# Layernorms moved into the preceding blocks, and layer 1's coupling in pieces of 256 columns

**Trace summary.** One profiled execution on the slowest core, in us unless ns is written; L12 is line 12 of the kernel. 1 busy time (PEld: TensorE's weight loads), 2 busy tenths in 40 slices (PEclk: granted clock), 3 DMA queues, 4 the chain that ended last, 5 costly groups with the idle time before them and its releaser, 6 DMA issues. The chain is left out here.

```text
span 537.9 us, 8983 instructions; the slowest of 8 cores (534.7 to 537.9 us)
## 1 busy us (share of the span) xinstructions
PE 441.7 (82%) x2946; PEld 264.9 (49%) x2946; DVE 340.3 (63%) x936; ACT 307.7 (57%) x739; POOL 173.0 (32%) x179
## 2 busy tenths in 40 slices
PE   3939178699999999898926888699999858899993
PEld 2834133335536464555514556453666344477772
DVE  2976585565547585857543453457888134799983
ACT  4915762626343352616324465567999255699992
POOL 0002292202022050606033600151750013699950
PEclk9986577799999999999976778599999958999997
DMA  4870505800000000000002874055320002500000
GB/s 119 180 233 0 159 2 158 244 6 2 0 2 1 0 1 0 2 0 1 1 3 31 236 158 126 10 136 122 75 55 3 0 2 81 135 21 2 3 1 21
DMA packets 14598, 31.37 MB, mean 58 GB/s; under 512 B 4708, under 2 KB 8756, under 8 KB 13748
## 3 DMA queue, kind: packets, MB, share of 16 engines
q1 hardware_dynamic: 14548, 30.74, 22.5%
HBM read 28.77 MB, written 1.97 MB: 57 GB/s over the span
## 5 line engine op out<-in xcount | busy, mean ns | idle before, releaser
L1421 ACT ACTIVATE l_sc<-l_sc,l_nmax 128x512 f32<-128x512 f32 (+3 forms) x128 | 81.1, 637 | 6.4 <-DVE l_nmax L1486 6.1
L1486 DVE CUSTOM_DVE_ANT_0 l_sc<-bank,l_gb 128x512 f32<-128x512 f32 (+3 forms) x128 | 71.8, 585 | 7.5 <-PE bank L1363 6.7
L1370 PE MATMUL bank<-ident,l_sc 128*128 128x128 f32 x416 | 69.2, 280 | 5.5 <-ACT l_sc L1421 4.2
L1370 PEld LDWEIGHTS bank<-ident,l_sc 128*128 128x128 f32 x416 | 47.7, 140 | 26.9 <-ACT l_sc L1421 23.5
L1454 POOL TENSOR_TENSOR l_gb<-l_position_bias,l_gate 128x512 f32<-128x512 f32 x56 | 58.0, 1062 | 8.3 <-DVE l_nmax L1486 8.3
L667 POOL TENSOR_TENSOR l_lda_upto<-l_upto,l_lda 128x512 f32<-128x512 f32 x20 | 20.2, 1040 | 117.3 <-DVE l_lda L809 117.3
L1363 PE MATMUL bank<-k_stack,q_stack 96*128 96x512 bf16 (+3 forms) x128 | 42.6, 343 | 0.7 <-DMA k_stack<-l_parts_dram_k 0.7
L1350 DVE COPY l_PT<-bank 128x512 f32<-128x512 f32 (+3 forms) x64 | 37.6, 588 | 3.4 <-PE bank L1370 3.0
L494 PE MATMUL bank<-l_xe,l_position_bias 128*128 128x512 f32 x64 | 34.2, 668 | 0.6 <-POOL l_xe L649 0.6
L745 ACT ACTIVATE l_t<-l_g 128x512 f32<-128x512 f32 (+1 forms) x14 | 8.8, 630 | 43.9 <-DVE l_g L875 43.9
L1348 ACT ACTIVATE l_PT<-bank 128x512 f32<-128x512 f32 (+3 forms) x64 | 32.2, 503 | 0.0
(11 more groups left out here) (394 smaller groups left out, 968.7 us busy)
## 6 DMA issues: line engine op xcount, KB each, us to landing
l_position_bias<-l_bias_rows_dram SPq DMA_DIRECT2D x16, 448.0 KB, 7.2
l_position_bias<-in_w SPq DMA_DIRECT2D x2, 2048.0 KB
l_xe<-moe_pick SPq DMA_DIRECT2D x1, 2048.0 KB, 9.7
l_position_bias<-moe_coef SPq DMA_DIRECT2D x1, 2048.0 KB, 10.3
l_share<-l_share_dram SPq DMA_DIRECT2D x4, 512.0 KB, 6.8
q_stack<-l_parts_dram_q SPq DMA_DIRECT2D x2, 864.0 KB
k_stack<-l_parts_dram_k SPq DMA_DIRECT2D x6, 288.0 KB
l_parts_dram_q<-l_parts SPq DMA_DIRECT2D x6, 128.0 KB, 1.7
```

The costliest lines, as they stand in the source:

```text
L1370: last = pe.transpose(ps[TURN_BANKS[n % NTURN]][:, j * P:(j + 1) * P], sc[:, n % RING_TILES, j * P:(j + 1) * P], mem["ident"][:, :])
L1421: act.activation(sc[:, n % RING_TILES, 0:k], sc[:, n % RING_TILES, 0:k], ACT.Exp, scale=-1.0, bias=nmax[:, n:n + 1], accum_out=rsum[:, i, ...
L1486: dve.tensor_tensor_reduce(sc[:, n % RING_TILES, 0:k], mem["ps"][SCORE_BANKS[n % NBUF]][:, 0:k], b, 1.0, 3e38, ALU.add, ALU.min, nmax[:, n ...
```

**Timings so far.**

| what | value |
|---|---|
| time, median of 3 runs | 539.14 us (539.12 to 540.84) |
| the profiled execution's own time | 540.01 us |
| its span, slowest core (all cores) | 537.9 us (534.7 to 537.9) |
| granted TensorE clock, by core | 0.888 to 0.901 |
| PE busy | 441.7 us (82%) |
| DVE busy | 340.3 us (63%) |
| ACT busy | 307.7 us (57%) |
| first layernorm, first matmul to last product | 6.16 to 11.69 us |
| layer 1's block, first instruction to last addition | 290.74 to 337.53 us |
| layer 2's block, first instruction to last addition | 344.49 to 432.20 us |
| last addition of layer 3 ends; store issued | 533.34; 534.79 us |

**Computes.**

```python
def _layernorm(x, axis=-1, eps=1e-05):
    m = jnp.mean(x, axis=axis, keepdims=True)
    v = jnp.var(x, axis=axis, keepdims=True)
    return (x - m) / jnp.sqrt(v + eps)

# layer 1's f: a coupling network, three cycles
def _twist(x):
    o_r, o_i, p_r, p_i = jnp.split(x, 4, axis=-1)
    return jnp.concatenate([p_r, -p_i, -o_r, o_i], axis=-1)
gf = _global_net(x.mean(axis=1, keepdims=True), ...)
out = x
for _ in range(NUM_CYCLES):
    tf = _coupling_net(out, ...)           # four small dense layers, gelu and a final sigmoid
    combined = 0.7 * gf + 0.3 * tf
    coupling = BASE_COUPLING + adaptive_range * (combined - 0.5) * 2.0
    out = out + coupling * _twist(out)

x = L0_attn_u
xn = _layernorm(x, axis=-1)
s = _L0_attn_ref(xn, ...)                  # a recurrence over the tokens
g = _silu(_L0_ffn_ref(xn, ...))            # a mixture of eight experts
x = x + s * g
...                                        # layers 1, 2 and 3 in the same way
```

**Patch.** The block `layernorm_stage` goes. Three helpers compute a layernorm in two halves of 256 columns inside the block that produces `x`. A matrix `centre` (identity minus 1/128) gives `x` minus its mean in one matmul; it stays in PSUM, from where ScalarE squares it and VectorE multiplies it. The first layernorm has a block `first_norm`, which takes in the setting up of constants and the load of `ident`, with `x0` requested first. In layer 0 the last expert's addition moves from POOL to VectorE, and the gate, the product and the addition to `x0` go in halves. Layer 1's network and coupling go in two pieces of 256 columns, the coupling in two operations per piece (`fix` adds the constant part once per cycle), and its last `Silu` becomes a `Tanh` and one more operation per chunk. Semaphore groups of their own (`signals`) are merged into others, and layer 3 stores the output itself, in halves.

```diff
+HALVES = [slice(h * TOK // 2, (h + 1) * TOK // 2) for h in range(2)]
+def norm_on_tensor(pe, s, mem, x, banks, outs_per_half):
+    ps = mem["ps"]
+    for h, cols in enumerate(HALVES):
+        pe.wait_ge(s["x_out"], outs_per_half * (h + 1))
+        pe.matmul(ps[banks[h]][:, 0:HALF], mem["centre"][:, :], x[:, cols], start=True, stop=True).then_inc(s["n_centred"], 1)
+    for h, cols in enumerate(HALVES):
+        pe.wait_ge(s["n_squared"], h + 1)
+        pe.matmul(ps[banks[2 + h]][:, 0:HALF], mem["ones_mean"][:, :], mem["n_sq"][:, cols], start=True, stop=True).then_inc(s["n_var"], 1)
+def norm_on_scalar(act, s, mem, banks):
+    for h, cols in enumerate(HALVES):
+        act.wait_ge(s["n_centred"], h + 1)
+        act.activation(sq[:, cols], ps[banks[h]][:, 0:HALF], ACT.Square).then_inc(s["n_squared"], 1)
+    for h, cols in enumerate(HALVES):
+        act.wait_ge(s["n_var"], h + 1)
+        act.activation(rs[:, cols], ps[banks[2 + h]][:, 0:HALF], ACT.Ln, bias=mem["eps"][:, 0:1]).then_inc(s["n_ln"], 1)
+        act.wait_ge(s["n_ln"], h + 1)
+        act.activation(rs[:, cols], rs[:, cols], ACT.Exp, scale=-0.5).then_inc(s["n_rstd"], 1)
+def norm_on_vector(dve, s, mem, dst, banks):
+    for h, cols in enumerate(HALVES):
+        dve.wait_ge(s["n_rstd"], h + 1)
+        dve.tensor_tensor(dst[:, cols], mem["ps"][banks[h]][:, 0:HALF], mem["n_rs"][:, cols], ALU.mult).then_inc(s["n_out"], 1)
...
 # layer 0, the end of the recurrence
@@ PE
                 last.then_inc(s["out_mm"], 1)
+                norm_on_tensor(pe, s, mem, out["x1"], NORM_BANKS, 1)
                 pe.wait_ge(s["worst_done"], 1)
@@ ACT
-                    act.wait_ge(s["summed"], NE)
-                    act.activation(out["gate"][:, :], out["gate"][:, :], ACT.Silu).then_inc(s["gate_done"], 1)
+                    for h, cols in enumerate(HALVES):
+                        act.wait_ge(s["gated"], h + 1)
+                        act.activation(out["gate"][:, cols], out["gate"][:, cols], ACT.Silu).then_inc(s["gate_done"], 1)
                     act.preload_act_table_set("natural_log_exp_and_others")
+                norm_on_scalar(act, s, mem, NORM_BANKS)
                 t1, Yb = sweeps[LAST]["t1"], sweeps[LAST]["Yb"]
                 for j in range(2):
                     act.wait_ge(s["diff"], j + 1)
@@ DVE
+                    for cols in HALVES:
+                        dve.tensor_tensor(out["gate"][:, cols], out["gate"][:, cols], w["tmp"][(NE - 1) % 2][:, cols], ALU.add).then_inc(s["gated"], 1)
+                # product and addition to x0 in halves, ahead of the reduction to worst
...
+                norm_on_vector(dve, s, mem, out["xn"], NORM_BANKS)
 # layer 1
@@ PE and ACT: NCHK chunks of CH columns become PIECES halves
-                    pe.matmul(ps[n % NFB][0:rows[l], 0:CH], layer_w[l][:, :], src, start=True, stop=True).then_inc(s["mm"], 1)
+                    pe.matmul(ps[n % NFB][0:rows[l], 0:HALF], layer_w[l][:, :], src, start=True, stop=True).then_inc(s["mm"], 1)
...
-            layer(2, 0, range(0, NFB))
+            layer(2, 0)
             for i in range(TILES):
                 turned(i)
-            layer(2, 0, range(NFB, NCHK))
             layer(2, 1)
...
-            act.preload_act_table_set("silu_and_others")
-            for k in range(NCHK):
-                act.wait_ge(s["read"], (CYCLES - 1) * NCHK + k + 1)
-                act.activation(g[:, k, :], xn[:, CHUNKS[k]], ACT.Silu).then_inc(s["silu_done"], 1)
+            for h in range(PIECES):
+                act.wait_ge(s["read"], (CYCLES - 1) * PIECES + h + 1)
+                act.activation(g[:, 2 * h:2 * h + 2, :]..., xn[:, HALVES[h]], ACT.Tanh, scale=0.5).then_inc(s["tanh_done"], 1)
@@ DVE
+            def fix(c):
+                dve.wait_ge(s["twisted"], c + 1)
+                if c:
+                    dve.wait_ge(s["read"], c * PIECES)
+                dve.scalar_tensor_tensor(fixed[:, :], ps[TWIST_BANK][:, :], base[:, 0:1], xn[:, :], ALU.mult, ALU.add).then_inc(s["fixed_done"], 1)
             def couple(c):
-                for k in range(NCHK):
-                    dve.wait_ge(s["acted"], step(c, 3, k) + 1)
-                    dve.tensor_scalar(hid[:, k, :], hid[:, k, :], arc[:, 0:1], base[:, 0:1], ALU.mult, ALU.add).then_inc(s["cpl_done"], 1)
-                    dve.tensor_tensor(cpl[:, k % 2, :], hid[:, k, :], ps[TWIST_BANK][:, CHUNKS[k]], ALU.mult).then_inc(s["tw_done"], 1)
-                    dve.tensor_tensor(xn[:, CHUNKS[k]], xn[:, CHUNKS[k]], cpl[:, k % 2, :], ALU.add).then_inc(s["read"], 1)
+                for k in range(PIECES + 1):
+                    if k < PIECES:
+                        dve.wait_ge(s["acted"], step(c, 3, k) + 1)
+                        dve.scalar_tensor_tensor(cpl[:, k, :], hid[:, k, :], arc[:, 0:1], ps[TWIST_BANK][:, HALVES[k]], ALU.mult, ALU.mult).then_inc(s["tw_done"], 1)
+                    if k:
+                        dve.tensor_tensor(xn[:, HALVES[k - 1]], cpl[:, k - 1, :], fixed[:, HALVES[k - 1]], ALU.add).then_inc(s["read"], 1)
...
 # the ends of the blocks of layers 1 and 2: the same three calls, on their engines
+            norm_on_tensor(pe, s, mem, x, AFTER_BANKS, NCHK // 2)
+            norm_on_scalar(act, s, mem, AFTER_BANKS)
+            norm_on_vector(dve, s, mem, xb, AFTER_BANKS)
...
 # layer 3, SyncE
+                for h, cols in enumerate(HALVES):
+                    sp.wait_ge(s["x_out"], NCHK // 2 * (h + 1))
+                    sp.dma_start(out[:, cols], x[:, cols]).then_inc(s["out_stored"], 16)
 # the start
+def first_norm(nc, mem, A, x0, xn, loads, prepare_loaded):
+            sp.dma_start(x0[:, :], A["x0"]).then_inc(s["x_out"], 16)
+            sp.dma_start(mem["centre"][:, :], A["centre"]).then_inc(s["centre_loaded"], 16)
+            sp.dma_start(mem["ident"][:, :], A["ident"]).then_inc(s["ident_loaded"], 16)
+            for dst, src in loads:
+                sp.dma_start(dst, src).then_inc(prepare_loaded, 16)
...
+            norm_on_tensor(pe, s, mem, x0, BANKS, 8)
...
+            norm_on_scalar(act, s, mem, BANKS)
...
+            norm_on_vector(dve, s, mem, xn, BANKS)
```

More of the change, by code:

```diff
@@ L114, with layer0 @@
 BF16 = mybir.dt.bfloat16
-def layer0(nc, mem, A, x1, f, pb, bias_dram, prepared, later):
+def layer0(nc, mem, A, x1, xn, f, pb, bias_dram, prepared, later):
     with ExitStack() as ctx:
@@ L145, in layer0 @@
         mix["coef_dram"] = nc.dram_tensor("moe_coef", (NE, TOK), F32, kind="Internal").ap()
-        with signals(nc, *ROUTED) as routed:
-            with ExitStack() as setup, signals(nc, "x_loaded", "prepare_loaded", "mixer_loaded") as own:
+        routed, own = prepared, prepared
+        if True:
+            with ExitStack() as setup:
                 def own_sb(name, shape, dt=F32):
@@ L162, in layer0 @@
                 prepare = prepare_memory(lambda name, shape: setup.enter_context(nc.sbuf_tensor("l3_" + name, shape, F32)), m, A)
[L164 to L169, removed]
+                first_norm(nc, mem, A, x0, xn, prepare["loads"], own["prepare_loaded"])
                 prepare_stage(nc, mem, own["prepare_loaded"], f, prepare, bias_dram, prepared,
@@ L895, in _ @@
                 t1, rs = m["t1"], m["rs"]
-                for e in newly_weighable(LAST + 1) if w is not None else ():
-                    weigh(e)
+                if w is not None:
+                    for e in newly_weighable(LAST + 1):
+                        weigh(e)
+                    dve.wait_ge(s["summed"], NE - 1)
+                    dve.wait_ge(s["weighted"], NE)
+                    for cols in HALVES:
+                        dve.tensor_tensor(out["gate"][:, cols], out["gate"][:, cols], w["tmp"][(NE - 1) % 2][:, cols], ALU.add).then_inc(s["gated"], 1)
+                dve.wait_ge(s["out_mm"], 1)
+                for h, cols in enumerate(HALVES):
+                    if w is not None:
+                        dve.wait_ge(s["gate_done"], h + 1)
+                    dve.tensor_tensor(out["scaled"][:, cols], ps[0][:, cols], out["gate"][:, cols], ALU.mult).then_inc(s["scaled"], 1)
+                for h, cols in enumerate(HALVES):
+                    dve.wait_ge(s["scaled"], h + 1)
+                    dve.tensor_tensor(out["x1"][:, cols], out["scaled"][:, cols], out["x0"][:, cols], ALU.add).then_inc(s["x_out"], 1)
                 dve.wait_ge(s["diff"], 2)
@@ L978, in attend_and_couple @@
     qT, kT, vb, sc, PT, diag, nmax, rsum, rinv = (t[k] for k in ("qT", "kT", "vb", "sc", "PT", "diag", "nmax", "rsum", "rinv"))
-    half, hid, cpl, gm, g1, g2, gt, arc, base = (t[k] for k in ("half", "hid", "cpl", "gm", "g1", "g2", "gt", "arc", "base"))
-    g = mem["ln_xc"]
+    half, hid, cpl, gm, g1, g2, gt, arc, base, fixed = (t[k] for k in ("half", "hid", "cpl", "gm", "g1", "g2", "gt", "arc", "base", "fixed"))
+    g = mem["ln_sq"]
+    AFTER_BANKS = (0, 1, 2, 3)
     NFB, TWIST_BANK, GC_BANK = 3, 3, 7
@@ L985, in keys @@
         return (i + 1) * P
+    PIECES = len(HALVES)
     def step(c, l, k):
```

(79 more changed lines are left out.)

142 lines of the change are left out of this document (54 added, 88 removed).

**Outcome.** Faster: a run takes 2.6% less time than it did.

| what | before | changed |
|---|---|---|
| time, median | 539.56 us (539.12 to 540.84, 4 runs) | 526.01 us (524.95 to 529.05, 4 runs) |
| ratio, 95% interval | 1 | 0.9735 (0.9700 to 0.9769) |
| profiled execution: own time; span | 540.01; 537.9 us | 525.94; 524.2 us |
| the eight spans | 534.7 to 537.9 us | 512.5 to 524.2 us |

A forecast was written before the change was run, and what follows sets the result against it. No single engine was taken to bound the changed parts, only serial chains of small operations with boundaries between blocks. Savings of 3.9 + 7.5 + 3.0 + 2.3 + 0.9 + 2.3 + 1.4 = 21.3 us gave 518 us, range 512.5 to 525.

The forecast's parts named there:

- The start and the end of layer 0: Kernel start: x0 requested first, 2.3 us saved; end of layer 0: layernorm, boundary and clearing leave, block ends later, net 3.9 us.
- Layer 1 (7.5 us): Layer 1's network and coupling: three cycles save 1.5, 3.5 and 3.5 us, less 1 us for the final product.
- The first cycle: First of layer 1's three coupling cycles: 1.5 us saved.
- The final product: Product at the end of layer 1: expected to become longer, costing 1 us.
- Between layers: Boundaries with layernorm: 3.0 us saved between layers 2 and 3, 2.3 us between layers 1 and 2.
- The end (1.4 us): End of the kernel: the output store waits for no boundary, 1.4 us saved.
- the merged semaphore groups (0.9 us): Semaphore groups merged into others: 0.9 us saved.
- The clock: TensorE at half speed for some 24 us of layers 2 and 3's work: about 542 us; any slower result had chance 0.02.

**Why the prediction was wrong by 8 us, point by point.**

The main cause of the measured time: in the first measurement the change (layernorms inside the blocks before them, layer 1's coupling in halves, x0 requested first) took 21.5 us out of everything ahead of layer 3, and 8.6 us of it were given back in layer 3, because TensorE was held at a granted clock of 0.81 there on six of eight cores. On the two cores with clock 1.00 in the same execution the spans were 512.5 and 515.6 us. Run again unaltered on two chips, the changed kernel took 517.1 and 518.4 us (medians); on the second of them the kernel before, beside it, took 540.5 us.

- **The start and the end of layer 0.** Forecast were 2.3 us gained at the start, 2.6 us lost at the end of layer 0, where ScalarE normalises ahead of the copies that POOL waits for, and 6.5 us gained behind it (the layernorm, a boundary and a clearing). This came as forecast. VectorE's last product in layer 0 starts at 267.0 us in place of 270.0, 3.0 us earlier (2.3 us in the mean of the eight cores); x0 is requested at 0.74 us in place of 3.39. From there to ScalarE's last copy 3.1 us were lost (6.6 to 9.7 us). So POOL's last addition ends at 279.1 us in place of 278.9, and TensorE's first matmul of layer 1 comes 5.5 us after it in place of 11.9: 6.4 us gained.
- **Layer 1 (7.5 us).** Measured 10.3 us, from TensorE's first matmul to the last addition (46.8 to 36.5 us). The first cycle, up to the first coupling operation, became 1.8 us shorter (1.5 forecast), the second went from 13.5 to 9.0 us (3.5 us forecast, 4.5 measured), the third from 15.1 to 12.2 us (3.5 and 2.9). The final product was forecast as a loss of 1 us, and with the last coupling it came out 1.1 us shorter: this term had the wrong sign.
- **Between layers.** The stretch from layer 2's last addition to layer 3's first instruction, with the layernorm in it, became 3.1 us shorter (3.0 forecast), the one ahead of layer 2 1.5 us shorter (2.3 forecast). With the old layernorm block put back ahead of layer 3 alone, beside the changed kernel on one chip, the time was 521.5 us against 517.1: 2.2 us of it lie ahead of layer 3's start, and 1 to 2 us in the opening of layer 3, which then runs at half clock for longer.
- **The end (1.4 us) and the merged semaphore groups (0.9 us).** The end gave 0.8 us: the store starts earlier, but the span still ends 3.8 us after the last addition. What the merged groups gave was not isolated by any run.
- **The clock (the step that failed).** The sum took layer 3 as unchanged. The prediction named the clock as the way to a slower time, put it at 24 us for work at half speed, and set it aside because no row showed it. What came was smaller and of another kind: not half clock for a while, but 0.81 from 9.1 to 10.5 us after layer 3's start to the end of the heads, but for one spell of half clock. Layer 3 took 102.0 us in place of 93.5, since TensorE, not ScalarE, then sets the pace of the heads. A range whose upper end was 525 us left no room for it.

The sum of all other steps was right within 2 us: 21.3 us were forecast, and 23.2 us lie between the slowest spans, 537.9 us before and 514.7 us when the changed kernel was run again. In part that is luck. Layer 1 gave 2.8 us more than forecast, most of it by the wrong sign of the final product, and layer 3 at full clock took 91.9 us in place of 93.5, which was not forecast at all. These cover what the boundary ahead of layer 2 and the end fell short by, and the 0.9 us of the merged groups, which no run shows.

Why the clock fell was first put down to the change: with less of a low spell before it, layer 3 opens at full clock 3.8 to 4.2 us after its start, in place of 5.5 us on six cores of the kernel before. That theory fell. Cores 2 and 3 of the same execution opened layer 3 just as the other six did, at full clock after 4.1 us, and had no 0.81. Two cores of the kernel before had opened it at full clock from its first instruction, without 0.81 anywhere; core 2, whose layer 3 starts at 439.1:

```profile
439.10:443.10 4.00, 3.54 (x23) 2.74 (x24) 1.66 (x3) 3.36 (x5) 1.81 (x1) 1.00 0.04 13
443.10:447.10 4.00, 3.53 (x15) 1.75 (x13) 3.66 (x8) 2.15 (x4) 0.00 (x0) 1.00 0.20 70
```

The unaltered changed kernel, profiled again on two chips, showed no 0.81, and with four idle matmuls that keep the clock full from layer 3's first instruction on it took 517.9 us, without 0.81. Pairs of neighbouring cores some 9 us behind occurred for the kernel before as well, in five of seven executions of one measurement (one pair each, mean clock 0.864 to 0.877). So 0.81 is no fixed property of the changed kernel, but differs from measurement to measurement (chip or hour, which the runs can't part) and from execution to execution.

Still open is what sets the 0.81 off, and whether the change raises its odds. In the first measurement all five executions of the changed kernel had at least one pair at 521 us or more (11 of 20 pairs), while four executions of the kernel before took 539.1 to 540.8 us, with no pair back in the one whose cores are known. In the two later measurements that held both kernels, the changed kernel had 2 long pairs of 16 and none of 16, the kernel before 5 of 28 and none of 28. The kernel before with only the layernorm ahead of layer 3 moved into layer 2's block had 4 long pairs of 44, while the kernel before beside it had no single long pair in 52 (in two of its executions four cores were some 30 to 40 us behind).

The Trainium skill, "TensorE: Matmul & The Clock Gate", section "Part 1: The HAM clock gate", tells of a peak-current limiter that takes a die to 13/16 (0.8125) of the clock within about 5 to 20 us of a third core on it starting dense matmuls, and holds it there while the load lasts. The 0.81, its onset 9.1 to 10.5 us after layer 3's start and its lasting to the end of the heads agree with that. That it takes "the whole die" does not: cores 2 and 3 had no 0.81 in layer 3 while cores 0 and 1 of their die had it. Nor does layer 2: from 360 to 400 us of the same execution TensorE was busy for 36.9 to 37.6 us of 40 on all eight cores, at a granted clock of 1.00.

**What to carry to other kernels.**

Look at spans and clocks of all cores before explaining a time: here two cores of the first profile already showed the 513 to 516 us that the change is worth, and the other six the 9 us that the clock took back. An experiment that undoes a part must have the changed kernel beside it on the same chip; without it, putting the old layernorm back ahead of layer 3 looked 7 us faster than the change (518.9 against 526.0 us), and with it it was 4.4 us slower (521.5 against 517.1 us). A block has begun for the chain of work when the engine that it waits for has begun: with the change, the stretch from layer 0's last addition to ScalarE's first instruction of layer 1 shrank by 9.9 us, but that to TensorE's first matmul by 6.4 us. Where a program has 8 cores and a long dense part on TensorE, a forecast should carry a separate case for that part at 0.81 of the clock.

**What the runs showed of the hardware that was not expected.**

- A third level of granted clock beside 0.50 and 1.00: 0.81, steady to the second digit in every window over some 80 us. It cost 9 to 11% of the time (105.5 us against 95.4 to 96.6 us from layer 3's start), less than the 23% (an estimate, 1/0.81) by which TensorE's own work gets longer, because ScalarE had set the pace before.
- It comes in pairs of neighbouring cores (0 and 1, 2 and 3, 4 and 5, 6 and 7), by the profile of one execution and the spans of the others. In the first measurement's five executions the long pairs were one, three, three, two and two of the four: cores 6 and 7 in all five, 4 and 5 in three, 0 and 1 in two, 2 and 3 in one.
- Its odds differ from measurement to measurement: 11 of 20 pairs of the changed kernel were long in the first, 2 of 16 (both in one execution, 524.0 to 529.8 us) in the second, none of 16 in the third, by the spans of the cores.
- Behind the branch on the flag at the end of layer 0 TensorE starts late. Its first matmul came 5.3 to 6.5 us after POOL's last addition in the kernel before and 5.5 to 6.5 us after it in the changed kernel (eight cores each), while ScalarE's first instruction came 1.9 us after it in the changed kernel. The profile shows nothing that TensorE waits for there, and the cause was not isolated.
